# Newton iterations on packed columns, and a reordered Householder step, in an on-chip eigensolver

## The chip, the cores and the metric

The kernel runs on one core of one Trainium2 chip. The metric is device time in microseconds (us), lower is better. The engines named are TensorE (PE, its weight loads PEld), VectorE (DVE), ScalarE (ACT), GpSimd (POOL) and the queue of SyncE that issues transfers (SP). PSUM is where TensorE writes; SBUF is where everything else lives.

## The reference

The input is x, 128 x 64 x 256 float32, and one graph of 64 nodes, `adj` (64 x 64). Four graph layers follow each other, each with a residual and a layer norm. Only the first needs an eigendecomposition, of one 64 x 64 symmetric matrix:

```python
deg = jnp.sum(A, axis=0) + jnp.sum(A, axis=1) - jnp.diagonal(A)
L_norm = d_inv_sqrt[:, None] * (jnp.diag(deg) - A) * d_inv_sqrt[None, :]
_, U = jnp.linalg.eigh(L_norm)
agg = jnp.einsum('mn,bnd->bmd', U.T, features)
h = jax.nn.relu(agg @ W1 + b1)
return jnp.einsum('nm,bmd->bnd', U, h @ W2 + b2)
```

Layers 1 to 3 (a graph convolution with two batch norms, an edge attention, and two convolutions followed by LSTMs over windows of 1 to 4 nodes) are not touched by the change.

## The kernel before

`spectral_basis` makes U (and its transpose) and is over at about 523 us; the four layers follow it and cannot start without U. It has a program of its own for each engine, written by hand with semaphores; instructions run on each engine in the order in which they are written. It has two stages.

**Tridiagonal stage** (`reflect(k)` on DVE, the loops `for k in range(reflectors)` on PE and ACT, 62 steps). Step k takes column k of the matrix `mat`, makes a Householder vector v and applies it from both sides. What a step does, by the lines of the profile:
- L350 and L351 on PE put the rank-2 update of the matrix into PSUM. L494 on DVE reads its column k, adds the old matrix's column and masks it: this is `tails[:, k]`. L496 then adds the whole update to `mat`.
- L337, L339 and L341 on PE give the square sum (`square_out`), the square sum and the leading element `alpha` (`pair_out`), and the column as a row (`x_row_out`). L278 on ACT takes the square root into c(7).
- L499 to L517 on DVE are small operations on one column of 64: sign, `least`, `some`, `signed`, `size`, the vector `vecs` (L510, `v_in`), `gamma`, `inverse`, a correction to `row_half` and `minus` (L517, `minus_in`).
- L346 on PE multiplies v by the matrix (`a_v_out`), L521 and L523 on DVE make the dot product and `row_u` (`rows_in`), L282 on ACT makes `row_scaled` (`scaled_in`). The next L350 waits for the last two.
- Beside this runs the update of Q: L354 on PE (v times Q, waits `q_in`), L285 on ACT (`row_q`), L332 on PE (`q_update`), L532 on DVE.

**Merging stage** (`merge(l)` on DVE, l = 0 to 5): divide and conquer. At level l the spectrum is that of blocks of 2 << l rows; each of the 64 partitions solves its own secular equation by 14 Newton turns (L667 to L675), in which row i of `origin` (poles minus shift) and of `rest` (masses) has 64 columns. All columns outside the row's own block have mass 0. A turn is four operations on 64x64 (subtract, reciprocal, and two that also sum over the columns into `s0` and `s1`) and four on 64x1. PE and ACT have a few short matmuls and square roots between them, and from level 2 on the projection of x (L391 and L315) as filling work, four groups a level. `link` is an instruction followed by a wait for its own completion; `go` issues without waiting.

Of the kernel before, what the change touches and what calls it, by code (L numbers as in the profile page):

```python
# [22 lines left out]
N = 64  # L23
# [8 lines left out]
class Chain:  # L32
# [5 lines left out]
    def go(self, ins):  # L38

        ins.then_inc(self.sem, 1)  # L40
        self.n += 1
# [43 lines left out]
class Mem:  # L85
# [40 lines left out]
def spectral_basis(nc, m, io):  # L126
# [6 lines left out]
    with ExitStack() as ctx:  # L133
# [11 lines left out]
        row_scaled = [sb(f"row_scaled{s}", [1, N]) for s in range(2)]  # L145
        row_dot = sb("row_dot", [1, 1])
        vecs = sb("vecs", [N, N - 2])
        tails = sb("tails", [N, N - 2, 2])
        vt = sb("vt", [N, N])
        sgn_row = sb("sgn_row", [N, N])  # L150
# [1 line left out]

        heads, rhos, pick = sb("heads", [N, LEVELS]), sb("rhos", [N, LEVELS]), sb("pick", [N, LEVELS, N])
        big = [sb(f"big{i}", [N, N]) for i in range(14)]
        dup = sb("dup", [N, 2 * P])
        ps = m.ps
        tables_in = sem("tables_in")
# [8 lines left out]
        v_in, a_in, a_v_out, minus_in = sem("v_in"), sem("a_in"), sem("a_v_out"), sem("minus_in")  # L166
        scaled_in, rows_in, update_out = sem("scaled_in"), sem("rows_in"), sem("update_out")
        q_v_out, q_row_in, q_update_out, q_in = (sem(k) for k in ("q_v_out", "q_row_in", "q_update_out", "q_in"))
        sq2_in, sq2_out = sem("sq2_in"), sem("sq2_out")
        d_in, d_out, mass_in, mass_out, marks_in, marks_out = (  # L170
            sem(f"dc_{k}") for k in ("d_in", "d_out", "mass_in", "mass_out", "marks_in", "marks_out"))
# [18 lines left out]
        def c(i, w=1):  # L190
            return col[:, i:i + w]
# [8 lines left out]
        with nc.Block() as block:  # L200
# [70 lines left out]
            def _(act):  # L271

                act.wait_ge(sqrt_in, 1)
                act.activation(c(4, 2), c(2, 2), ACT.Sqrt).then_inc(sqrt_out, 1)

                for k in range(reflectors):
# [3 lines left out]
                    act.activation(row_half[:, :], ps[0:1, 512:512 + N], ACT.Copy, scale=0.5).then_inc(half_in, 1)  # L280
                    act.wait_ge(minus_in, k + 1)
                    act.activation(row_scaled[k % 2][:, :], row_half[:, :], ACT.Copy, scale=col[0:1, 24:25])\  # L282
                        .then_inc(scaled_in, 1)
                    act.wait_ge(q_v_out, k + 1)
                    act.activation(row_q[:, :], ps[0:1, 1536:1536 + N], ACT.Copy).then_inc(q_row_in, 1)  # L285

                act.wait_ge(tail_in, 1)
                act.wait_ge(bd_adj_in, 32)
# [34 lines left out]
            def _(pe):  # L323
# [6 lines left out]
                def q_update(k):  # L330
                    pe.wait_ge(q_row_in, k + 1)
                    pe.matmul(ps[0:N, 2560:2560 + N], row_scaled[k % 2][:, :], row_q[:, :], start=True, stop=True)\  # L332
                        .then_inc(q_update_out, 1)

                for k in range(reflectors):
                    pe.wait_ge(tail_in, k + 1)
                    pe.matmul(ps[0:N, 0:1], tails[:, k, 0:1].broadcast_to([N, N]), tails[:, k, 0:1], start=True, stop=True)\  # L337
                        .then_inc(square_out, 1)
                    pe.matmul(ps[0:N, 3072:3074], tails[:, k, 0:1].broadcast_to([N, N]), tails[:, k, :],  # L339
                              start=True, stop=True).then_inc(pair_out, 1)  # L340
                    pe.matmul(ps[0:1, 512:512 + N], tails[:, k, 0:1], eye, start=True, stop=True).then_inc(x_row_out, 1)  # L341
                    if k:
                        q_update(k - 1)
                    pe.wait_ge(a_in, k + 1)
                    pe.wait_ge(v_in, k + 1)
                    pe.matmul(ps[0:1, 1024:1024 + N], vecs[:, k:k + 1], mat[:, turned(k)], start=True, stop=True)\  # L346
                        .then_inc(a_v_out, 1)
                    pe.wait_ge(scaled_in, k + 1)
                    pe.wait_ge(rows_in, k + 1)
                    pe.matmul(ps[0:N, 2048:2048 + N], row_scaled[k % 2][:, :], row_u[:, :], start=True, stop=False)  # L350
                    pe.matmul(ps[0:N, 2048:2048 + N], row_u[:, :], row_scaled[k % 2][:, :], start=False, stop=True)\  # L351
# [84 lines left out]
            def _(dve):  # L436
# [42 lines left out]

                square, alpha = ps[0:N, 3072:3073], ps[0:N, 3073:3074]  # L480
                half_sign, some, least, signed, size, gamma, inverse, minus = (c(i) for i in range(17, 25))
                link(dve.tensor_copy(tails[:, :, 1], T["first"][:, 0:reflectors]))

                def reflect(k):
                    e_k, mask = T["first"][:, k:k + 1], T["from_first"][:, k:k + 1]
                    update = ps[0:N, 2048:2048 + N]

                    if k == 0:
                        tt(tails[:, k, 0:1], A[:, k:k + 1], mask, ALU.mult).then_inc(tail_in, 1)
                        dve.sem_inc(a_in, 1)  # L490
                    else:
                        dve.wait_ge(update_out, k)
                        before = mat[:, turned(k - 1)]
                        stt(tails[:, k, 0:1], update[:, k:k + 1], before[:, k:k + 1], mask, ALU.add, ALU.mult)\  # L494
                            .then_inc(tail_in, 1)
# [4 lines left out]
                    signs_made = ch.n  # L500
                    go(ts(least, square, 1e-30, None, ALU.max))
                    go(ts(some, square, 1e-28, None, ALU.is_gt))
                    dve.wait_ge(dve_step, signs_made)
                    go(ts(signed, e_k, half_sign, 2.0, ALU.mult, ALU.mult))
                    sign_made = ch.n
                    go(ts(size, alpha, half_sign, 2.0, ALU.mult, ALU.mult))
                    dve.wait_ge(dve_step, sign_made)

                    dve.wait_ge(sqrt_out, k + 2)
                    stt(vecs[:, k:k + 1], signed, c(7), tails[:, k, 0:1], ALU.mult, ALU.add).then_inc(v_in, 1)  # L510
                    dve.wait_ge(dve_step, sign_made + 1)
                    link(stt(gamma, size, c(7), least, ALU.mult, ALU.add))
                    link(dve.reciprocal(inverse, gamma))
                    dve.wait_ge(half_in, k + 1)
                    link(stt(row_half[:, k + 1:k + 2], half_sign[0:1, :], col[0:1, 7:8], row_half[:, k + 1:k + 2],
                             ALU.mult, ALU.add))
                    ts(minus, inverse, some, -2.0, ALU.mult, ALU.mult).then_inc(minus_in, 1)  # L517

                    dve.wait_ge(minus_in, k + 1)
# [67 lines left out]
                def merge(l):  # L587
# [75 lines left out]
                    link(ttr(tmp2, wts, tmp, 1.0, 0.0, ALU.mult, ALU.add, own))  # L663
                    link(tt(rest, wts, tmp2, ALU.subtract))

                    for _ in range(NEWTON):
                        link(ts(tmp, origin, mu, None, ALU.subtract))  # L667
                        link(recip(tmp2, tmp))
                        link(stt(inv, tmp2, 1.0, rest, ALU.mult, ALU.mult, accum_out=s0))
                        link(stt(tmp, inv, mu, tmp2, ALU.mult, ALU.mult, accum_out=s1))  # L670
                        at = put(stt(den, s0, 1.0, s1, ALU.add, ALU.add))
                        go(stt(num, s1, mu, own, ALU.mult, ALU.add))
                        after(at)
                        link(recip(root2, den))
                        link(tt(mu, num, root2, ALU.mult))  # L675
# [1836 lines left out]
```

## Time and the profile before

| | |
|---|---|
| median of 3 runs | 2584.87 us (2581.81 to 2585.78) |
| the profiled execution | 2582.78 us, its span 2581.0 us |
| PE / DVE / ACT / POOL busy | 81% / 64% / 42% / 11% of the span |
| DVE busy, 258 to 520 us (merging) | 234.98 of 262.00 us |
| DVE instructions, whole program | 4961 |

A time in a row counts from the start of the span. The profiled execution is 1.8 us longer than its span, and 2.1 us under the median of the runs.

### The profile page before, as it was taken

How to read it: one execution, taken by the hardware profiler on the slowest of the kernel's cores; microseconds unless marked ns; L12 is line 12 of the kernel's file. 1: busy time of each engine (PE TensorE's matmuls, PEld its weight loads, DVE VectorE, ACT ScalarE, POOL GpSimd, SP SyncE). 2: the span in 40 equal slices, each digit the busy share in tenths (PEclk: the TensorE clock that was granted, in tenths of full speed). 3: DMA queues.
4: the chain of work that ended last, by engine and by line, in shares of the span. 5: the costliest groups of instructions: out<-in, count | busy, mean ns of one | idle time of the engine just before them, and what ended most of it. 6: DMA issues, size and time to landing. Idle time of an engine off the chain costs nothing. (4 is left out here: it accounts for less than half of the span.)

```text
span 2581.0 us, 36506 instructions
## 1 busy us (share of the span) xinstructions
PE 2101.8 (81%) x12614; PEld 1196.6 (46%) x12614; DVE 1651.1 (64%) x4961; ACT 1082.7 (42%) x1984; POOL 279.3 (11%) x292
## 2 busy tenths in 40 slices
PE   5666123288988487979896998999999999999988
PEld 3443123265634344444434775444445666544446
DVE  5666988876588797676766666664455444443347
ACT  2223001014766254545444443774444444343336
POOL 0000000000066001010101111441111000000000
PEclk9999556589999598989898999999999999999999
DMA  6000000000000000000001224000000000000003
GB/s 237 1 1 1 0 33 33 1 1 1 1 1 1 27 2 1 1 1 1 1 1 33 93 83 164 0 17 0 0 0 33 0 0 0 17 0 0 0 0 131
DMA packets 20822, 59.23 MB, mean 23 GB/s; under 512 B 3731, under 2 KB 12819, under 8 KB 16339
## 3 DMA queue, kind: packets, MB, share of 16 engines
q1 hardware_dynamic: 18582, 49.22, 5.5%
q0 software_dynamic: 2112, 8.39, 0.9%
q8 instruction: 71, 1.16, 0.2%
q14 instruction: 57, 0.47, 0.1%
HBM read 42.89 MB, written 14.71 MB: 22 GB/s over the span
## 5 line engine op out<-in xcount | busy, mean ns | idle before, releaser
L2220 ACT ACTIVATE gate<-ps,lstm_bias,lstm_scale 128x512 f32<-128x512 f32 (+1 forms) x504 | 353.1, 723 | 373.9 <-PE ps L2186 352.9
L2186 PE MATMUL ps<-state,wh 128*128 128x512 f16 (+1 forms) x1728 | 322.4, 346 | 0.0
L2175 PE MATMUL ps<-T,wx 128*128 x1392 | 304.4, 377 | 0.5 <-ACTq L2228 0.5
L2175 PE MATMUL ps<-T,wx_first 128*128 x1632 | 282.0, 331 | 14.3 <-ACTq L2209 9.7
L2186 PEld LDWEIGHTS ps<-state,wh 128*128 128x128 f16 x1728 | 168.9, 98 | 147.8
L2254 DVE TENSOR_TENSOR gate<-gate 128x512 f32<-128x512 f32 (+1 forms) x72 | 44.0, 611 | 293.5 <-ACT gate L2220 285.4
L2175 PEld LDWEIGHTS ps<-T,wx_first 128*128 128x128 f16 x1632 | 156.6, 96 | 136.9 <-issue 21.7
L2175 PEld LDWEIGHTS ps<-T,wx 128*128 128x128 f16 x1392 | 133.1, 96 | 168.5 <-issue 1.0
L2285 POOL COPY T<-state 128x512 f16 (+1 forms) x144 | 122.4, 914 | 791.0 <-DVE state L2269 791.0
L2267 DVE SCALAR_TENSOR_TENSOR gate<-gate 128x512 f32<-128x512 f32 (+1 forms) x144 | 102.2, 709 | 95.0 <-ACT gate L2230 95.0
L419 PE MATMUL ps<-tab,big 64*64 64x64 f32 x12 | 2.8, 338 | 152.2 <-DVE big L687 152.2
L1274 POOL TENSOR_TENSOR l_kept<-l_kept,l_agg 128x512 f16<-128x512 f32 x64 | 80.2, 1284 | 343.9 <-DVE l_agg L1416 343.9
L2230 ACT ACTIVATE gate<-cell 128x512 f32<-128x512 f32 (+1 forms) x144 | 83.7, 581 | 78.1 <-DVE cell L2252 56.0
L1633 PE MATMUL ps<-l_w_halves,l_xt 128*128 128x260 f16 (+1 forms) x768 | 96.8, 276 | 17.5 <-DVE l_xt L1896 16.2
L763 ACT ACTIVATE X<-X,norm_shift,norm_scale 128x256 f32<-128x256 f32 x192 | 104.3, 594 | 5.7 <-DVE norm_shift L782 5.7
L1633 PEld LDWEIGHTS ps<-l_w_halves,l_xt 128*128 128x128 f16 x768 | 69.8, 98 | 54.3 <-DVE l_xt L1896 33.2
L2269 DVE TENSOR_TENSOR state<-gate,state 128x512 f16<-128x512 f32 (+1 forms) x144 | 91.6, 636 | 5.0
L1911 DVE TENSOR_SCALAR leaky<-ps 128x512 f32<-128x512 f32 x128 | 81.9, 681 | 8.5 <-PE ps L1644 8.5
L1295 PE MATMUL ps<-l_agg,l_w_halves 128*128 128x512 f16 x384 | 85.3, 379 | 0.6 <-DVE l_agg L1407 0.6
L1307 PE MATMUL ps<-l_agg,l_w_halves 128*128 128x512 f16 x256 | 77.5, 384 | 8.3 <-POOL l_kept L1274 8.3
L350 PE MATMUL ps<-row_u,row_scaled 1*64 1x64 f32 x124 | 27.4, 322 | 65.6 <-DVE row_u L523 65.6
L1788 ACT ACTIVATE leaky<-ps 128x512 f32<-128x512 f32 x128 | 69.5, 595 | 20.7 <-PE ps L1644 15.8
(498 smaller groups left out, 3803.1 us busy)
## 6 DMA issues: line engine op xcount, KB each, us to landing
split_raw<-in_l_split SPq DMA_DIRECT2D x14, 1024.0 KB, 4.8
X<-in_x POOLq DMA_DIRECT2D x4, 2048.0 KB, 23.4
x_turned<-in_x_t SPq DMA_DIRECT2D x4, 2048.0 KB, 18.5
out<-end_done SPq DMA_DIRECT2D x16, 512.0 KB, 2.9
split<-split_halves SPq DMA_DIRECT2D x6, 1024.0 KB, 4.8
wh<-split SPq DMA_DIRECT2D x3, 1024.0 KB, 4.8
wx<-split SPq DMA_DIRECT2D x2, 1024.0 KB, 6.4
l_w<-in_l_w SPq DMA_DIRECT2D x2, 512.0 KB, 10.7
```

The lines of the kernel that those rows point to most:

```text
L763: ins = nc.scalar.activation(x, x, ACT.Identity, bias=m.norm_shift[:, bass.ds(u, 1)], scale=m.norm_scale[:, bass.ds(u, 1)])
L1274: pool.tensor_tensor(low(i, h), after(i, h), high(n), ALU.subtract).then_inc(hid_low_in, 1)
L1295: mm = pe.matmul(B_PS[h], m.l1_w1[:, a, k, h * P:(h + 1) * P], agg[i % 2][:, b, k, :], start=k == 0 and a + b == 0, stop=k == 1 and a == 1)
L1633: mm = pe.matmul(bank(0 if j else query_banks[u % 2])[:, cols], xt[:, a, c, :], w_halves[:, b, c, of], start=n + c == 0, stop=n + c == 3)
L1911: ts(leaky[GATHERED[j]][:, :], bank(2 + GATHERED[j]), 0.0, None, ALU.max).then_inc(leaky_in, 1)
L2175: mm = pe.matmul(bank, w_x[:, a, k, col:col + P], x, start=k == 0 and a + b == 0, stop=t == 0 and k == 1 and a == 1)
L2186: mm = pe.matmul(gate_bank(c, q), w_h[:, a, k, col:col + P], state[last][:, b, k, 0:C], start=False, stop=k == 1 and a == 1)
L2220: ins = nc.scalar.activation(gate[c][q][:, 0:C], ps[:, (c * 4 + q) * 512:(c * 4 + q) * 512 + C], ACT.Tanh if q == 2 else ACT.Sigmoid, bias ...
L2230: nc.scalar.activation(tanh_c[c][:, 0:C], cell[:, c, 0:C], ACT.Tanh).then_inc(tanh_in, 1)
L2267: ch.link(nc.vector.scalar_tensor_tensor(h, go, HALVES_TOP, h, ALU.mult, ALU.mult))
L2269: tt(low, h, high, ALU.subtract).then_inc(state_in, 1)
L2285: ins = pool.tensor_copy(rows[:, k, :, p - 1:p - 1 + (nw - 1) * p + 1:p, bass.ds(i * (nb // 2), nb // 2), s], windows(state[(p - 1 + slot) ...
```

## The change

Two parts. In `merge(l)`, for every level but the last, `origin` is multiplied by the block mask `same`, and a reduction over the blocks folds the 64 columns of both operands onto 2 << l columns (all but the row's own block add zeros); the 14 turns then run on these.

```diff
+                    size = 2 << l
+                    poles, masses, gaps, inverses, terms = origin, rest, tmp, tmp2, inv
+                    if size < N:
+                        link(tt(tmp, origin, same, ALU.mult))
+                        poles, masses, gaps, inverses, terms = (packed[:, j, 0:size] for j in range(5))
+                        go(dve.tensor_reduce(poles, tmp.rearrange("p (b c) -> p c b", c=size), AX, ALU.add))
+                        link(dve.tensor_reduce(masses, rest.rearrange("p (b c) -> p c b", c=size), AX, ALU.add))
+
                     for _ in range(NEWTON):
-                        link(ts(tmp, origin, mu, None, ALU.subtract))
-                        link(recip(tmp2, tmp))
-                        link(stt(inv, tmp2, 1.0, rest, ALU.mult, ALU.mult, accum_out=s0))
-                        link(stt(tmp, inv, mu, tmp2, ALU.mult, ALU.mult, accum_out=s1))
+                        link(ts(gaps, poles, mu, None, ALU.subtract))
+                        link(recip(inverses, gaps))
+                        link(stt(terms, inverses, 1.0, masses, ALU.mult, ALU.mult, accum_out=s0))
+                        link(stt(gaps, terms, mu, inverses, ALU.mult, ALU.mult, accum_out=s1))
```

In the tridiagonal step, PE makes the one column that the next step needs ahead of the whole update, and the product of v with Q moves behind the next step's x_row; on ACT `row_q` moves ahead of `row_scaled`; on DVE the vector is made as `signed` x root minus `opposite`, and the end of the scalar chain is reordered.

```diff
@@ PE
                     if k:
-                        q_update(k - 1)
+                        q_product(k - 1)
                     pe.wait_ge(a_in, k + 1)
                     pe.wait_ge(v_in, k + 1)
                     pe.matmul(ps[0:1, 1024:1024 + N], vecs[:, k:k + 1], mat[:, turned(k)], start=True, stop=True)\
                         .then_inc(a_v_out, 1)
+                    if k:
+                        q_update(k - 1)
                     pe.wait_ge(scaled_in, k + 1)
                     pe.wait_ge(rows_in, k + 1)
+                    pe.matmul(ps[0:N, 3584:3585], scaled[:, :], row_u[:, column], start=True, stop=False)
+                    pe.matmul(ps[0:N, 3584:3585], row_u[:, :], scaled[:, column], start=False, stop=True)\
+                        .then_inc(column_out, 1)
...
-                    pe.wait_ge(q_in, k + 1)
-                    pe.matmul(ps[0:1, 1536:1536 + N], vecs[:, k:k + 1], mat[:, N:2 * N], start=True, stop=True)\
-                        .then_inc(q_v_out, 1)
+                q_product(reflectors - 1)
                 q_update(reflectors - 1)
@@ DVE
+                        dve.wait_ge(column_out, k)
+                        before = mat[:, turned(k - 1)]
+                        stt(tails[:, k, 0:1], ps[0:N, 3584:3585], before[:, k:k + 1], mask, ALU.add, ALU.mult)\
+                            .then_inc(tail_in, 1)
                         dve.wait_ge(update_out, k)
...
+                    dve.wait_ge(tail_in, k + 1)
+                    dve.wait_ge(sqrt_out, k + 2)
+                    go(stt(opposite[:, :], e_k, c(7), tails[:, k, 0:1], ALU.mult, ALU.subtract))
                     dve.wait_ge(pair_out, k + 1)
...
-                    go(ts(signed, e_k, half_sign, 2.0, ALU.mult, ALU.mult))
+                    go(stt(signed, alpha, 0.0, twice[:, k:k + 1], ALU.is_ge, ALU.mult))
...
-                    stt(vecs[:, k:k + 1], signed, c(7), tails[:, k, 0:1], ALU.mult, ALU.add).then_inc(v_in, 1)
+                    stt(vecs[:, k:k + 1], signed, c(7), opposite[:, :], ALU.mult, ALU.subtract).then_inc(v_in, 1)
```

`twice` is a table made once, twice the unit vectors. One semaphore (`column_out`) and three tiles are new.

The order on TensorE in one tridiagonal step, before; `row_q` and `row_scaled` rows are the Q update, `mat,vecs` rows the products with v (L346 with the matrix, L354 with Q):

```order
L337 MATMUL ps<-tails 64x1 [waits tail_in]
L339 MATMUL ps<-tails 64x2
L341 MATMUL ps<-tab,tails 1x64
L332 MATMUL ps<-row_q,row_scaled 64x64 [waits q_row_in]
L346 MATMUL ps<-mat,vecs 1x64 [waits v_in,a_in]
L350 MATMUL ps<-row_u,row_scaled 64x64 [waits rows_in,scaled_in]
L351 MATMUL ps<-row_scaled,row_u 64x64
L354 MATMUL ps<-mat,vecs 1x64 [waits q_in]
```

The same step after (L366 and L367 are the column, L345 the product with Q):

```order
L350 MATMUL ps<-tails 64x1 [waits tail_in]
L352 MATMUL ps<-tails 64x2
L354 MATMUL ps<-tab,tails 1x64
L345 MATMUL ps<-mat,vecs 1x64 [waits q_in]
L359 MATMUL ps<-mat,vecs 1x64 [waits v_in,a_in]
L340 MATMUL ps<-row_q,row_scaled 64x64 [waits q_row_in]
L366 MATMUL ps<-row_u,row_scaled 64x1 [waits rows_in,scaled_in]
L367 MATMUL ps<-row_scaled,row_u 64x1
L369 MATMUL ps<-row_u,row_scaled 64x64
L370 MATMUL ps<-row_scaled,row_u 64x64
```

The column's two matmuls now stand ahead of the update; the Q product stands between x_row and v times the matrix, where the Q update stood; the Q update stands behind v times the matrix.

The order on VectorE from the reading of the pair to the dot product and `row_u`, before; L499 to L502 read `alpha` and `square` from PSUM:

```order
L499 TENSOR_SCALAR col<-ps 64x1 [waits pair_out]
L501 TENSOR_SCALAR col<-ps 64x1
L502 TENSOR_SCALAR col<-ps 64x1
L504 TENSOR_SCALAR col<-tab,col 64x1 [waits eig_dve_step]
L506 TENSOR_SCALAR col<-ps,col 64x1
L510 SCALAR_TENSOR_TENSOR vecs<-col,tails 64x1 [waits sqrt_out,eig_dve_step]
L512 SCALAR_TENSOR_TENSOR col<-col 64x1 [waits eig_dve_step]
L513 RECIPROCAL col<-col 64x1 [waits eig_dve_step]
L515 SCALAR_TENSOR_TENSOR row_half<-col,row_half 1x1 [waits half_in,eig_dve_step]
L517 TENSOR_SCALAR col<-col 64x1 [waits eig_dve_step]
L521 ISA row_tmp,row_dot<-ps,row_half,col 1x64 [waits a_v_out,minus_in]
L521 ISA row_dot 1x1
```

And after, from `opposite` (L519) to the dot product (L548):

```order
L519 SCALAR_TENSOR_TENSOR opposite<-tab,col,tails 64x1 [waits sqrt_out,tail_in]
L521 TENSOR_SCALAR col<-ps 64x1 [waits pair_out]
L523 SCALAR_TENSOR_TENSOR col<-ps,twice 64x1
L525 TENSOR_SCALAR col<-ps 64x1
L527 TENSOR_SCALAR col<-ps,col 64x1 [waits eig_dve_step]
L530 SCALAR_TENSOR_TENSOR vecs<-col,opposite 64x1 [waits eig_dve_step]
L531 TENSOR_SCALAR col<-ps 64x1
L533 SCALAR_TENSOR_TENSOR col<-col 64x1 [waits eig_dve_step]
L536 RECIPROCAL col<-col 64x1 [waits eig_dve_step]
L539 SCALAR_TENSOR_TENSOR row_half<-col,row_half 1x1 [waits half_in]
L543 TENSOR_SCALAR col<-col 64x1 [waits eig_dve_step]
L548 ISA row_tmp,row_dot<-ps,row_half,col 1x64 [waits a_v_out,minus_in,eig_dve_step]
```

`vecs` no longer stands as the first instruction that waits for the square root, `opposite` does; the reciprocal (L536) is followed by the correction of `row_half` (L539), which no longer waits for it.

On VectorE at level 0 of the merging, after: the mask, the two reductions and one Newton turn. `big12` is `origin`, `big7` is `tmp`, `big6` is `rest`:

```order
L696 TENSOR_TENSOR big7<-big12,tab 64x64 [waits eig_dve_step]
L698 TENSOR_REDUCE packed<-big7 64x2 [waits eig_dve_step]
L699 TENSOR_REDUCE packed<-big6 64x2
L702 TENSOR_SCALAR packed<-packed,col 64x2 [waits eig_dve_step]
L703 RECIPROCAL packed<-packed 64x2 [waits eig_dve_step]
L704 SCALAR_TENSOR_TENSOR packed,col<-packed 64x2 [waits eig_dve_step]
L705 SCALAR_TENSOR_TENSOR packed,col<-packed,col 64x2 [waits eig_dve_step]
L706 SCALAR_TENSOR_TENSOR col<-col 64x1 [waits eig_dve_step]
L707 SCALAR_TENSOR_TENSOR col<-col 64x1
L709 RECIPROCAL col<-col 64x1 [waits eig_dve_step]
L710 TENSOR_TENSOR col<-col 64x1 [waits eig_dve_step]
```

What moved: the first three rows are new, and the four wide operations of a turn have 2 columns where they had 64 (4, 8, 16 and 32 at levels 1 to 4; level 5 keeps 64).

## Rows read from the trace of the kernel before

**Rows 1.** Waits, 258 to 520 us: who waits for whom, us in total, times, longest.

```profile
PE ps L419 <- DVE big L687: 152.2, 6, 33.3
```

**Rows 2.** Windows: length, busy us (count) of PE, PEld, DVE, ACT, POOL, PEclk, DMA, GB/s.

```profile
258.00:520.00 262.00, 64.58 (x354) 55.23 (x354) 234.98 (x1387) 14.27 (x32) 5.68 (x22) 0.61 0.04 17
```

**Rows 3.** Source line L494: min/median/max ns, first and last start.

```profile
L494 DVE SCALAR_TENSOR_TENSOR tails<-ps,mat,tab x61: 208/209/212, 18.7 to 247.3; 64x1 f32<-64x1 f32 x61
```

**Rows 4.** Timeline, one tridiagonal step: start us, length us, engine, line, operation.

```profile
204.80 0.44 PE L350 MATMUL ps<-row_u,row_scaled 1*64 1x64 f32 x2 [1.05 <-DVE row_u L523]
...
205.04 0.42 PE L351 MATMUL ps<-row_scaled,row_u 1*64 1x64 f32 x2
...
205.38 0.37 PE L354 MATMUL ps<-mat,vecs 64*1 64x64 f32 x2
205.49 0.21 DVE L494 SCALAR_TENSOR_TENSOR tails<-ps,mat,tab 64x1 f32<-64x1 f32 x1 [0.71 <-PE ps L351]
...
205.76 0.37 PE L337 MATMUL ps<-tails 64*64 64x1 f32 x2
...
205.99 0.35 PE L339 MATMUL ps<-tails 64*64 64x2 f32 x2
206.16 0.16 ACT L278 ACTIVATE col<-ps 64x1 f32<-64x1 f32 x1 [0.16 <-PE ps L337]
...
206.38 0.15 DVE L499 TENSOR_SCALAR col<-ps 64x1 f32<-64x1 f32 x1 [0.55 <-PE ps L339]
206.45 0.14 DVE L501 TENSOR_SCALAR col<-ps 64x1 f32<-64x1 f32 x1
...
206.57 0.47 PE L332 MATMUL ps<-row_q,row_scaled 1*64 1x64 f32 x2
...
206.83 0.20 DVE L510 SCALAR_TENSOR_TENSOR vecs<-col,tails 64x1 f32<-64x1 f32 x1
206.96 0.20 DVE L512 SCALAR_TENSOR_TENSOR col<-col 64x1 f32<-64x1 f32 x1
...
207.18 0.37 PE L346 MATMUL ps<-mat,vecs 64*1 64x64 f32 x2
207.20 0.15 DVE L513 RECIPROCAL col<-col 64x1 f32<-64x1 f32 x1
207.39 0.21 DVE L515 SCALAR_TENSOR_TENSOR row_half<-col,row_half 1x1 f32<-1x1 f32 x1
207.63 0.20 DVE L517 TENSOR_SCALAR col<-col 64x1 f32<-64x1 f32 x1
...
207.87 0.27 DVE L521 CUSTOM_DVE_ANT_0 row_tmp<-ps,row_half,col 1x64 f32<-1x64 f32 x1
...
208.18 0.27 DVE L523 SCALAR_TENSOR_TENSOR row_u<-row_half,row_dot,ps 1x64 f32<-1x64 f32 x1
...
208.60 0.44 PE L350 MATMUL ps<-row_u,row_scaled 1*64 1x64 f32 x2 [1.05 <-DVE row_u L523]
```

**Rows 5.** Timeline of DVE, one Newton turn at level 0 (272.08 begins the next).

```profile
270.06 0.25 DVE L667 TENSOR_SCALAR big<-big,col 64x64 f32<-64x64 f32 x1
270.35 0.55 DVE L668 RECIPROCAL big<-big 64x64 f32<-64x64 f32 x1
270.92 0.22 DVE L669 SCALAR_TENSOR_TENSOR big<-big 64x64 f32<-64x64 f32 x1
...
271.19 0.28 DVE L670 SCALAR_TENSOR_TENSOR big<-big,col 64x64 f32<-64x64 f32 x1
...
271.51 0.15 DVE L671 SCALAR_TENSOR_TENSOR col<-col 64x1 f32<-64x1 f32 x1
...
272.08 0.25 DVE L667 TENSOR_SCALAR big<-big,col 64x64 f32<-64x64 f32 x1
```

**Rows 6.** Timeline, a reciprocal on two columns, in the setup.

```profile
8.23 0.16 DVE L458 RECIPROCAL col<-col 64x2 f32<-64x2 f32 x1 [0.27 <-ACT col L274]
```

**Rows 7.** Timeline of DVE, a reduction over 64 contiguous columns.

```profile
253.24 0.21 DVE L544 TENSOR_REDUCE col<-big 64x1 f32<-64x64 f32 x1
```

More of the change, by code:

```diff
@@ L147, in spectral_basis @@
         vecs = sb("vecs", [N, N - 2])
+        twice, opposite = sb("twice", [N, N - 2]), sb("opposite", [N, 1])
         tails = sb("tails", [N, N - 2, 2])
@@ L274, in _, with keep_q_row @@
                 act.activation(c(4, 2), c(2, 2), ACT.Sqrt).then_inc(sqrt_out, 1)
+                def keep_q_row(k):
+                    act.wait_ge(q_v_out, k + 1)
+                    act.activation(row_q[:, :], ps[0:1, 1536:1536 + N], ACT.Copy).then_inc(q_row_in, 1)
                 for k in range(reflectors):
@@ L283, in _ @@
                         .then_inc(scaled_in, 1)
-                    act.wait_ge(q_v_out, k + 1)
-                    act.activation(row_q[:, :], ps[0:1, 1536:1536 + N], ACT.Copy).then_inc(q_row_in, 1)
+                keep_q_row(reflectors - 1)
                 act.wait_ge(tail_in, 1)
@@ L333, in q_update, with q_product @@
                         .then_inc(q_update_out, 1)
+                def q_product(k):
+                    pe.wait_ge(q_in, k + 1)
+                    pe.matmul(ps[0:1, 1536:1536 + N], vecs[:, k:k + 1], mat[:, N:2 * N], start=True, stop=True)\
+                        .then_inc(q_v_out, 1)
                 for k in range(reflectors):
@@ L347, in _ @@
                         .then_inc(a_v_out, 1)
+                    if k:
+                        q_update(k - 1)
                     pe.wait_ge(scaled_in, k + 1)
                     pe.wait_ge(rows_in, k + 1)
-                    pe.matmul(ps[0:N, 2048:2048 + N], row_scaled[k % 2][:, :], row_u[:, :], start=True, stop=False)
-                    pe.matmul(ps[0:N, 2048:2048 + N], row_u[:, :], row_scaled[k % 2][:, :], start=False, stop=True)\
+                    scaled, column = row_scaled[k % 2], slice(k + 1, k + 2)
+                    pe.matmul(ps[0:N, 3584:3585], scaled[:, :], row_u[:, column], start=True, stop=False)
+                    pe.matmul(ps[0:N, 3584:3585], row_u[:, :], scaled[:, column], start=False, stop=True)\
+                        .then_inc(column_out, 1)
+                    pe.matmul(ps[0:N, 2048:2048 + N], scaled[:, :], row_u[:, :], start=True, stop=False)
+                    pe.matmul(ps[0:N, 2048:2048 + N], row_u[:, :], scaled[:, :], start=False, stop=True)\
                         .then_inc(update_out, 1)
-                    pe.wait_ge(q_in, k + 1)
-                    pe.matmul(ps[0:1, 1536:1536 + N], vecs[:, k:k + 1], mat[:, N:2 * N], start=True, stop=True)\
-                        .then_inc(q_v_out, 1)
+                q_product(reflectors - 1)
                 q_update(reflectors - 1)
@@ L481, in _ @@
                 half_sign, some, least, signed, size, gamma, inverse, minus = (c(i) for i in range(17, 25))
+                go(ts(twice[:, :], T["first"][:, 0:reflectors], 2.0, None, ALU.mult))
                 link(dve.tensor_copy(tails[:, :, 1], T["first"][:, 0:reflectors]))
@@ L501, in reflect @@
+                    signed_at = ch.n
                     go(ts(least, square, 1e-30, None, ALU.max))
[L502 to L509 removed]
@@ L510, in reflect @@
-                    stt(vecs[:, k:k + 1], signed, c(7), tails[:, k, 0:1], ALU.mult, ALU.add).then_inc(v_in, 1)
-                    dve.wait_ge(dve_step, sign_made + 1)
-                    link(stt(gamma, size, c(7), least, ALU.mult, ALU.add))
-                    link(dve.reciprocal(inverse, gamma))
+                    dve.wait_ge(dve_step, sign_at)
+                    go(ts(size, alpha, half_sign, 2.0, ALU.mult, ALU.mult))
+                    size_at = ch.n
+                    dve.wait_ge(dve_step, signed_at)
@@ L514, in reflect @@
+                    stt(vecs[:, k:k + 1], signed, c(7), opposite[:, :], ALU.mult, ALU.subtract).then_inc(v_in, 1)
+                    go(ts(some, square, 1e-28, None, ALU.is_gt))
+                    dve.wait_ge(dve_step, size_at)
+                    go(stt(gamma, size, c(7), least, ALU.mult, ALU.add))
+                    gamma_at = ch.n
+                    dve.wait_ge(dve_step, gamma_at)
+                    go(dve.reciprocal(inverse, gamma))
+                    inverse_at = ch.n
                     dve.wait_ge(half_in, k + 1)
-                    link(stt(row_half[:, k + 1:k + 2], half_sign[0:1, :], col[0:1, 7:8], row_half[:, k + 1:k + 2],
-                             ALU.mult, ALU.add))
+                    go(stt(row_half[:, k + 1:k + 2], half_sign[0:1, :], col[0:1, 7:8], row_half[:, k + 1:k + 2],
+                           ALU.mult, ALU.add))
```

11 lines of the change are left out of this document (7 added, 4 removed).

## The prediction

> **What bounds the kernel now.** I read the slices of the page first, to see how much of the span belongs to `spectral_basis`; then the waits and the busy time of its merging stage, and two stretches of the timeline. The program up to about 523 us is one serial chain, since no layer can start without U, so each microsecond taken from that chain should come off the span whole. Which engine holds it differs by stage.
>
> In the merging stage it is VectorE. TensorE's factor matmul (L419) waits 152.2 us in its six turns, always for VectorE [rows 1], and VectorE is busy 234.98 of 262 us there, while the granted TensorE clock is 0.61, between its two levels [rows 2]. The projection that fills TensorE is done long before: 152.2/6 is 25 us of slack per level, and the largest cut below is 8 us. It stays hidden.
>
> In the tridiagonal stage the chain changes engine. L494 starts first at 18.7 and last at 247.3 us, 61 times [rows 3], so a step takes 228.6/60 = 3.81 us. In one step [rows 4] I call S the start of L350 (204.80) and T the start of L337 (205.76). Then
> - S to T, 0.96 us: two update matmuls, L494 at S+0.69, the next matmul at S+0.96. TensorE still runs L354 until 205.75, so both the tail and TensorE are ready at about T.
> - T to the next S (208.60), 2.84 us: L499 at T+0.62, L510 (`vecs`) at T+1.07, gamma T+1.20, reciprocal T+1.44, correction T+1.63, `minus` T+1.87, dot product T+2.11, `row_u` T+2.42, next update T+2.84. This is VectorE without a gap, small operations of which most wait for the one before. L346 (end T+1.79) and the square root (end T+0.56) are early.
>
> **The change: Newton turns.** Four operations of a turn get narrower. Their latencies wide [rows 5] and narrow:
> - reciprocal 0.55 at 64 columns, 0.16 at 2 [rows 6]: 0.39, over 62 columns 6.3 ns each. This is the steep one.
> - subtract with a pointer 0.25, `minus` (L517), the same form on one column, 0.20 [rows 4]: 0.05.
> - product with sum 0.22 [rows 5], L671 on one column 0.15: 0.07. With a pointer 0.28, L512 on one column 0.20 [rows 4]: 0.08.
>
> Together 0.59 us at 2 columns, of a turn of 2.02 [rows 5]. I let it fall evenly with the columns left out, (64-c)/62: 1, 0.97, 0.90, 0.77 and 0.52 for c = 2, 4, 8, 16, 32, sum 4.16. Times 14 turns: 0.59 x 4.16 x 14 = 34.4 us. The narrow rows have no sum output; if the two summing forms and the subtract keep their length, only the reciprocal's 0.39 x 4.16 x 14 = 22.7 us is left. I take the full value, as the wide summing form (0.22) is as long as other wide operations, and the accumulator read behind it is a row of its own that doesn't see the width.
>
> Packing costs, on each of five levels, one 64x64 product (0.22 + 0.03 of wait; L667 to L668 is 0.29 for 0.25 [rows 5]) and two reductions. A reduction of 64 contiguous columns is 0.21 [rows 7]; the first is not waited for. I take 0.25 + 0.15 + 0.25 = 0.65, five times 3.3 us. No row here reads with a stride and writes several columns. Below, 0.6 a level (3 us); above, each reduction twice as long, 1.1 a level (5.5 us).
>
> The Vector Engine (DVE) Microarchitecture Reference of the Trainium skill (5.2, measured stream behaviour) speaks against the packing: a port keeps its rate only on pairs of adjacent words, and steps of single words cost up to 2.5 ns a column where 1.04 is normal. By that, an estimate from this page, the ten reductions would cost 10 x 64 x 1.46 ns = 0.9 us more; no run here shows it yet.
>
> Newton in all: 34.4 - 3.3 = 31.1 us gained, bounds 17.2 (22.7 - 5.5) and 31.4.
>
> **The change: T to S.** The scalar chain, with VectorE's spacings from [rows 4] (0.07 behind an instruction without pointer, L499 to L501; 0.13 behind one with, L510 to L512; 0.24 where the next waits for its result, 0.19 for the reciprocal): the first instruction is now `opposite`, which waits for the root: T+0.56 plus 0.04, so T+0.60. Sign 0.73, `signed` 0.80, `least` 0.87, `size` 0.94, `vecs` T+1.07. That is where it stood; removing a dependence and adding an instruction cancel. Then `some` 1.20, gamma 1.27, reciprocal 1.51, the correction at once at 1.58, `minus` 1.70, dot product 1.94 for 2.11 before. **Gain 0.17 us a step.** Product of v and matrix: the Q product takes the Q update's place at T+0.81 and is shorter (0.37 for 0.47), so it goes on at T+1.42 and ends T+1.79, 0.15 before it is needed. `row_q` on ScalarE follows at about T+1.22 to 1.43, the Q update on TensorE at T+1.72 to 2.19, all in the shadow until S at T+2.67. If that cover were gone, one Q matmul (0.37) would come on the path.
>
> **The change: S to T.** TensorE now issues four matmuls in a row instead of two plus the Q product. The spacing from L350 to L351 is 0.24 [rows 4], so the column's second begins at S+0.24. Reading starts 0.39 after the start of L339, a matmul of equal small width, so the tail operation begins at S+0.63, not S+0.69, and TensorE could go on 0.27 later (L494 to L337), at S+0.90. But the update's matmuls lie in between: they begin at S+0.47 and S+0.71. The matmul behind such one, in a wait, comes 0.34 later (L351 to L354, 205.04 to 205.38). That gives S+1.05, and since the tail is the same shape as L339 behind L337 I allow a little less: S+1.02. **Loss 0.06 us a step.** Nearest bounds: S+0.90 (only the tail counts; gain 0.06) and S+1.11 (TensorE ready only when L351 has ended, S+0.66 before, 0.45 later now; loss 0.15).
>
> Net 0.11 us a step, period 3.69; 61 steps 6.7, the first step 0.17 more. At the end of the stage the last Q product comes behind four matmuls instead of two: 0.45 lost; `twice` 0.13 lost. In all **6.3 us gained**, bounds 0.9 (0.02 a step) and 14 (0.23 a step). The whole update, `a_in`, ends near S+1.35 and is needed at T+1.39: nothing. Clearing one more semaphore: nothing I can price, under 0.1.
>
> **Sum.** 31.1 + 6.3 = 37.4 us. The profiled execution took 2582.8, so 2545.4; the median of the runs is 2.1 higher, and on that scale I forecast **2547.5 us**. Behind 523 us everything shifts: its loads are issued from semaphores of the same chain, or were in place in the first 60 us.
>
> **Rivals.**
> - **The narrow forms have a floor** (0.22). For it: no row with a sum output is narrow. Against: all rows without one shrink. Newton gains 17 to 23 us, in all 18 to 29, so 2556 to 2567; middle 2561.
> - **Weights are loaded ahead** (0.10). For it: L339 follows L337 after 0.23, of which its load is hidden. Against: L354 comes 0.34 behind L351, though what it waits for is long done [rows 4]. Then T comes at S+0.90, tridiagonal gain 14 us, 2540. The Trainium skill, TensorE: Matmul & The Clock Gate (architectural detail, on queue depths), says that the queue may pull weight loads ahead of matmuls in flight, which would allow it.
> - **The gain is given back behind 523 us** (0.03): something there runs by its own time, a load for instance. The time stays within 0.2%, about 2584. Against: such loads ended in the first slices.
> - **Slower** (0.03). The Q ring closes on the path: the column's matmuls stand behind the Q update, that behind `row_q`, that behind the Q product. By my times it has 0.5 us of slack (update over at T+2.19, S at T+2.67). To be slower than before, a step must grow by 31.1/62 = 0.50 us, so the ring must come 1.1 us later than I place it (0.5 of slack, 0.5, and the 0.11 gained). Then 2588 or more. Nothing in the rows is that long.
>
> **How the numbers follow.** Forecast 0.62 with a range of its own of 2540 to 2553 (the tridiagonal bounds and the packing's lower one); floor 0.22; loads ahead 0.10; no change 0.03; slower 0.03. Two executions of one kernel differ by up to 4 us here, and under 0.2% (5 us) nothing can be told from no change. The range 2537 to 2563 holds the forecast, the loads ahead and the greater part of the floor. Faster 0.94, same 0.03, slower 0.03.
>
> **What would show it.** Right: Newton turns of about 1.43, 1.45, 1.49, 1.56, 1.71 and 2.02 us at levels 0 to 5; a reciprocal of 0.16 at level 0 and about 0.35 at level 4; 61 tail operations at a period of 3.69; the dot product at T+1.94 and T at S+1.02. Wrong: summing operations that stay at 0.22 and 0.28 on two columns; reductions over 0.4 us; a dot product that waits for TensorE (the product of v) instead of for `minus`; a column matmul that waits behind the Q update; T later than S+1.1. Where turns and steps come out as said but the span doesn't, the loss lies behind the basis.

## The result and the profile after

The changed kernel takes 2559.1 us (median of 4, 2555.6 to 2560.0) against 2583.3 (median of 4): ratio 0.9904, interval 0.9887 to 0.9921. That is 24 us faster, where 37 were forecast (2547.5, range 2537 to 2563). The profiled execution took 2560.0 us, its span 2558.2.

The end of the basis moved as much as the whole. Source line of the copy that follows the last merge and so marks the end of the basis (L727 before, started at 519.5 us):

```profile
L762 DVE COPY dup<-mat x1: 188/188/188, 494.6 to 494.6; 64x64 f32<-64x64 f32 x1
```

So 24.9 us less up to here; behind it 2063.6 us are left (2558.2 - 494.6), before 2061.5 (2581.0 - 519.5). Nothing came or went there beyond the spread of single executions (in the thirteen traces of this case what is left behind this copy lies between 2059.2 and 2065.4 us).

Source line of the tail operation, answering to [rows 3]:

```profile
L512 DVE SCALAR_TENSOR_TENSOR tails<-ps,mat,tab x61: 208/209/211, 18.9 to 249.8; 64x1 f32<-64x1 f32 x61
```

The period is 230.9/60 = 3.85 us, where 3.81 stood and 3.69 was forecast: **the tridiagonal part made the kernel slower**, by 2.5 us at the last tail. Windows, answering to [rows 2], the first one the tridiagonal stage:

```profile
15.00:250.00 235.00, 174.45 (x1215) 127.78 (x1216) 143.96 (x1037) 56.91 (x243) 0.00 (x0) 1.00 0.15 54
...
258.00:520.00 262.00, 80.12 (x448) 67.85 (x449) 219.45 (x1431) 19.47 (x47) 5.75 (x22) 0.78 0.04 17
```

The granted clock in the tridiagonal stage is 1.00 (2.4 GHz). The second window isn't the merging stage alone any more: its last 25 us, from 494.6 on, belong to the layers behind the basis, so its busy time and clock can't be set against the 234.98 and 0.61 of [rows 2] as they stand.

Waits, 258 to 495 us, answering to [rows 1] (L436 is the factor matmul, L419 before):

```profile
PE ps L436 <- DVE big L722: 127.4, 6, 26.6
```

TensorE still waits for VectorE in all six turns, 21 us each for 25 before.

Timeline of one tridiagonal step, answering to [rows 4]:

```profile
207.07 0.34 PE L366 MATMUL ps<-row_u,row_scaled 1*64 1x1 f32 x2 [0.57 <-DVE row_u L550]
...
207.27 0.35 PE L367 MATMUL ps<-row_scaled,row_u 1*64 1x1 f32 x2
...
207.48 0.45 PE L369 MATMUL ps<-row_u,row_scaled 1*64 1x64 f32 x2
...
207.66 0.21 DVE L512 SCALAR_TENSOR_TENSOR tails<-ps,mat,tab 64x1 f32<-64x1 f32 x1 [0.60 <-PE ps L367]
207.73 0.42 PE L370 MATMUL ps<-row_scaled,row_u 1*64 1x64 f32 x2
...
208.08 0.37 PE L350 MATMUL ps<-tails 64*64 64x1 f32 x2
...
208.48 0.16 ACT L285 ACTIVATE col<-ps 64x1 f32<-64x1 f32 x1 [1.90 <-PE ps L350]
...
208.75 0.21 DVE L519 SCALAR_TENSOR_TENSOR opposite<-tab,col,tails 64x1 f32<-64x1 f32 x1 [0.35 <-ACT col L285]
...
209.21 0.20 DVE L530 SCALAR_TENSOR_TENSOR vecs<-col,opposite 64x1 f32<-64x1 f32 x1
...
209.41 0.20 DVE L533 SCALAR_TENSOR_TENSOR col<-col 64x1 f32<-64x1 f32 x1
...
209.56 0.37 PE L359 MATMUL ps<-mat,vecs 64*1 64x64 f32 x2 [0.39 <-DVE vecs L530]
209.65 0.15 DVE L536 RECIPROCAL col<-col 64x1 f32<-64x1 f32 x1
209.72 0.19 DVE L539 SCALAR_TENSOR_TENSOR row_half<-col,row_half 1x1 f32<-1x1 f32 x1
209.84 0.20 DVE L543 TENSOR_SCALAR col<-col 64x1 f32<-64x1 f32 x1
...
210.17 0.27 DVE L548 CUSTOM_DVE_ANT_0 row_tmp<-ps,row_half,col 1x64 f32<-1x64 f32 x1
...
210.49 0.27 DVE L550 SCALAR_TENSOR_TENSOR row_u<-row_half,row_dot,ps 1x64 f32<-1x64 f32 x1
...
210.90 0.34 PE L366 MATMUL ps<-row_u,row_scaled 1*64 1x1 f32 x2 [0.57 <-DVE row_u L550]
```

With S = 207.07 and T = 208.08: T is S+1.01 (forecast 1.02, before 0.96), the next S is T+2.82 (forecast 2.67, before 2.84). The 0.15 that is missing stands in two places. `opposite` (L519) starts at T+0.67, 0.11 behind the end of the root (208.64), where T+0.60 and 0.04 were forecast; the dot product (L548) starts 0.33 behind the start of `minus` (L543), not 0.24, and so at T+2.09, though the product of v (L359) had ended at T+1.85. In neither place is an engine late.

Timeline of VectorE at level 0: mask, reductions and one turn, answering to [rows 5]:

```profile
271.12 0.22 DVE L696 TENSOR_TENSOR big<-big,tab 64x64 f32<-64x64 f32 x1
271.37 0.21 DVE L698 TENSOR_REDUCE packed<-big 64x2 f32<-64x64 f32 x1
271.51 0.20 DVE L699 TENSOR_REDUCE packed<-big 64x2 f32<-64x64 f32 x1
271.74 0.22 DVE L702 TENSOR_SCALAR packed<-packed,col 64x2 f32<-64x2 f32 x1
272.00 0.16 DVE L703 RECIPROCAL packed<-packed 64x2 f32<-64x2 f32 x1
272.19 0.15 DVE L704 SCALAR_TENSOR_TENSOR packed<-packed 64x2 f32<-64x2 f32 x1
...
272.39 0.21 DVE L705 SCALAR_TENSOR_TENSOR packed<-packed,col 64x2 f32<-64x2 f32 x1
...
272.64 0.15 DVE L706 SCALAR_TENSOR_TENSOR col<-col 64x1 f32<-64x1 f32 x1
...
273.22 0.22 DVE L702 TENSOR_SCALAR packed<-packed,col 64x2 f32<-64x2 f32 x1
```

The turn is 1.48 us for 2.02, the packing 0.62 (271.12 to 271.74). On average over its 14 a turn takes 1.47, 1.49, 1.52, 1.60, 1.73 and 2.02 us at levels 0 to 5, and the packing takes 0.62, 0.71, 0.72, 0.71 and 0.62 at levels 0 to 4. Groups of VectorE in the merging, and the reduction over contiguous columns ahead of it (L571): line, operation, shape, count, busy us, mean ns:

```profile
L703 DVE RECIPROCAL packed<-packed 64x32 f32<-64x32 f32 x14 | 4.8, 345 | 0.5
...
L704 DVE SCALAR_TENSOR_TENSOR packed<-packed 64x32 f32<-64x32 f32 x14 | 2.6, 183 | 0.5
...
L698 DVE TENSOR_REDUCE packed<-big 64x8 f32<-64x64 f32 x1 | 0.3, 263 | 0.0
...
L571 DVE TENSOR_REDUCE col<-big 64x1 f32<-64x64 f32 x1 | 0.2, 211 | 0.0
```

### The profile page after: what moved, and what is told of

Its sections match the earlier page's. It is cut to its first block and busy times, and to the rows that moved or that the text cites. A ratio compares the mean times of both kernels' runs of the same rounds, so it can differ in the third digit from the quotient of the medians.

```text
span 2558.2 us, 37019 instructions
## 1 busy us (share of the span) xinstructions
PE 2120.3 (83%) x12862; PEld 1229.9 (48%) x12862; DVE 1622.8 (63%) x5039; ACT 1081.8 (42%) x1984; POOL 279.1 (11%) x292
## 5 line engine op out<-in xcount | busy, mean ns | idle before, releaser
L436 PE MATMUL ps<-tab,big 64*64 64x64 f32 x12 | 2.8, 338 | 127.4 <-DVE big L722 127.4
L1691 PE MATMUL ps<-leaky,l_a 128*32 128x512 f32 x512 | 68.4, 606 | 9.2 <-DVE leaky L1946 9.2
```

## The experiments

They ask three things: do the two parts add; why does the tridiagonal step not get shorter; and what is the early column worth. Each ratio is against runs of the kernel before that were made along with it. The period is read from the first and last start of the 61 tail operations, which tells 0.01 us a step, far under what the whole time tells. Where one time stands, it is one execution and only its trace counts.

**1 and 2. One part alone.** The kernel before with the packed turns; and the changed kernel with turns on 64 columns.

```diff
@@ 1: kernel before, in merge(l)
+                    if size < N:
+                        ... the packing and the turns of the change
@@ 2: changed kernel, in merge(l)
-                        link(ts(gaps, poles, mu, None, ALU.subtract))
+                        link(ts(tmp, origin, mu, None, ALU.subtract))
...
```

> The kernel before with the packed Newton turns alone. In the trace of the changed kernel the Newton turns take 1.47, 1.49, 1.52, 1.60, 1.73 and 2.02 us at levels 0 to 5 for 2.01 before, so 31.6 us less in all, and the packing takes about 0.65 us a level, 3.3 us: 28.3 us net. The tridiagonal tail operations start 2.5 us later there at the end of the stage. Theory A (the two parts add, and the tridiagonal part costs 3): this runs 28 us faster than before, about 2555, 3 us faster than the changed kernel, and the tail operations keep a period of 3.81 us. Rival B (the rest of the missing gain lies behind the basis, since work there goes by its own time): the basis is over 28 us earlier but the whole is only 24 faster, as for the changed kernel.

> The changed kernel with the Newton turns on 64 columns again, so the tridiagonal part of the change alone. Theory A: period 3.85 us for 3.81, basis over 3 us later than before, the whole 0.1% slower, which only the trace can tell from no change. Forecast of the prediction: period 3.69, 6 us faster.

The packing alone: 2555.8 us, ratio 0.9898 (0.9880 to 0.9917). Source lines of its tail operation and of the copy behind the merges:

```profile
L495 DVE SCALAR_TENSOR_TENSOR tails<-ps,mat,tab x61: 208/210/211, 18.5 to 247.1; 64x1 f32<-64x1 f32 x61
...
L736 DVE COPY dup<-mat x1: 186/186/186, 491.5 to 491.5; 64x64 f32<-64x64 f32 x1
```

The period is (247.1 - 18.5)/60 = 3.81, as before the change. The basis is over 28.0 us earlier (519.5 before). The whole is 28.0 shorter by the medians, but its interval leaves anything from 21 to 31. The tridiagonal part alone: 2588.5, ratio 1.0017 (1.0008 to 1.0027), period (249.7 - 18.7)/60 = 3.85, the basis over 3.1 us later (the copy at 522.6). Source line of its tail operation:

```profile
L511 DVE SCALAR_TENSOR_TENSOR tails<-ps,mat,tab x61: 209/210/211, 18.7 to 249.7; 64x1 f32<-64x1 f32 x61
```

The parts add, as A said: 28.0 less and 3.1 more make the 24.9 of the changed kernel. Rival B, a loss behind the basis, would give a whole 24 us shorter, and the whole times can't exclude that. The traces do: behind the copy 2059.9 us are left here (span 2551.4), 2061.5 before, so nothing was given back there.

**3 and 9. The waits ahead of `opposite`.** One wait left out; then both kept, in the other order.

```diff
@@ 3
-                    dve.wait_ge(tail_in, k + 1)
                     dve.wait_ge(sqrt_out, k + 2)
@@ 9
-                    dve.wait_ge(tail_in, k + 1)
                     dve.wait_ge(sqrt_out, k + 2)
+                    dve.wait_ge(tail_in, k + 1)
```

> The changed kernel, but the instruction that makes opposite waits for the square root alone; the wait for its own tail is left out, as the root is made from it. In the changed kernel it starts 0.11 us behind the end of the root, where the reciprocal of the merging stage, which waits for one semaphore, starts 0.04 behind its root. Theory W (a second semaphore in front of an instruction costs 0.07 us when the last one to be met is the last one waited for, though the other was met long before): it starts 0.04 behind, and the period falls by 0.07 to 3.78. Rival R (the 0.11 is the way from ScalarE to VectorE behind a read of PSUM): nothing moves, 3.85.

> The changed kernel with both waits of opposite kept but written in the other order, the root first and the tail second. Theory O (the order decides, not the number): opposite starts 0.04 us behind the end of the root, period 3.77, as without the second wait. Rival N (the number decides): 0.11 and 3.85 as in the changed kernel.

Without the second wait the period is (244.8 - 18.6)/60 = 3.77. Source line:

```profile
L512 DVE SCALAR_TENSOR_TENSOR tails<-ps,mat,tab x61: 210/210/211, 18.6 to 244.8; 64x1 f32<-64x1 f32 x61
```

With both, the root first, the first and last tail start at 18.7 and 244.9, which makes 3.77 as well. Timeline of that kernel, root and `opposite`:

```profile
204.39 0.16 ACT L285 ACTIVATE col<-ps 64x1 f32<-64x1 f32 x1 [1.89 <-PE ps L350]
...
204.59 0.21 DVE L519 SCALAR_TENSOR_TENSOR opposite<-tab,col,tails 64x1 f32<-64x1 f32 x1 [0.28 <-ACT col L285]
```

0.04 us behind the end of the root (204.55) instead of 0.11. The order decides; the second wait costs nothing when it is written second and already met. Rival R and rival N are out.

**4. The waits ahead of the dot product.**

```diff
-                    dve.wait_ge(dve_step, half_at)
                     dve.wait_ge(minus_in, k + 1)
+                    dve.wait_ge(dve_step, half_at)
                     dve.wait_ge(a_v_out, k + 1)
```

> The changed kernel, but the three waits in front of the dot product stand in the order minus, correction of the row, product of v and matrix; the changed kernel has the correction first. There the dot product starts 0.33 us behind the start of minus, before the change, with two waits, 0.24. Theory W (what counts is how many waits stand behind the one that is met last): now two stand behind minus instead of one, the dot product starts 0.33 or up to 0.40 behind, period 3.85 to 3.92. Rival C (what counts is the number of waits in all, three for two): the same 0.33, 3.85. Rival D (the correction's wait itself is met late): it starts 0.24 behind, period 3.76.

My theory at that time (W) had the order the wrong way round, and it missed: the dot product comes earlier, period (245.6 - 18.6)/60 = 3.78. Timeline:

```profile
206.34 0.20 DVE L543 TENSOR_SCALAR col<-col 64x1 f32<-64x1 f32 x1
...
206.60 0.27 DVE L548 CUSTOM_DVE_ANT_0 row_tmp<-ps,row_half,col 1x64 f32<-1x64 f32 x1
```

0.26 behind the start of `minus`, with the same three waits. Together with 9 the rule reads: the wait written first is the cheap one to be met last. C falls, as the number of waits is the same. D's number nearly came out (0.24 and 3.76), but not its reason: in the changed kernel's step the correction ends at 209.91, `minus` at 210.04, so the correction's wait is never the late one.

**5 and 11. The same on TensorE**, in the changed kernel and in the kernel of experiment 1.

```diff
-                    pe.wait_ge(scaled_in, k + 1)
                     pe.wait_ge(rows_in, k + 1)
+                    pe.wait_ge(scaled_in, k + 1)
```

> The changed kernel, but on TensorE the two waits ahead of the column's first matmul are written with rows_in first and scaled_in second. row_u is always the later of the two. Theory W, as the two runs before left it (of several waits in front of an instruction the one written first is the cheap one to be met last; met last in another place it costs 0.07 us): the column's matmul starts 0.34 instead of 0.41 us behind the start of row_u and the period falls from 3.85 to 3.78. Rival V (this is so on VectorE alone): nothing moves, 3.85.

> The kernel before with the packed Newton turns, its tridiagonal step untouched but for the order of the two waits ahead of the update's first matmul (rows_in written first). Theory O: period 3.74 for 3.81, basis 4.5 us earlier than with the packing alone, at about 487, the whole about 2551. Rival: what the exchange gave in the changed kernel (0.06) hangs on its order of matmuls, and nothing moves: 3.81, 2555.

Changed kernel: period (246.0 - 18.7)/60 = 3.79. Timeline of `row_u` and the column's matmul:

```profile
207.33 0.27 DVE L550 SCALAR_TENSOR_TENSOR row_u<-row_half,row_dot,ps 1x64 f32<-1x64 f32 x1
...
207.65 0.37 PE L366 MATMUL ps<-row_u,row_scaled 1*64 1x1 f32 x2 [0.48 <-DVE row_u L550]
```

The start of `row_u` and that of the matmul are 0.32 us apart, for 0.41. The period falls by 0.06 only, for in this run S to T is longer than in the changed kernel, 1.04 for 1.01 on average (L367 starts 0.24 behind L366, for 0.20); why is not known. On the step of the kernel before, the same exchange of two lines gives a period of (243.1 - 18.4)/60 = 3.745 for 3.81, the basis at 487.2 for 491.5, the whole 2553.5 (ratio 0.9891, 0.9875 to 0.9908) for 2555.8. Source line of its tail operation:

```profile
L495 DVE SCALAR_TENSOR_TENSOR tails<-ps,mat,tab x61: 208/209/211, 18.4 to 243.1; 64x1 f32<-64x1 f32 x61
```

The basis came as expected; the whole gave 2.3 of the 4.3 us, and a difference of 2 us is less than these whole times can tell.

**10. One more wait in the middle.**

```diff
                     dve.wait_ge(tail_in, k + 1)
+                    dve.wait_ge(square_out, k + 1)
                     dve.wait_ge(sqrt_out, k + 2)
```

> The changed kernel with one more wait in the middle ahead of opposite, for square_out, which is met long before the root. Theory O: each wait that is written last and met last is dear once, and the one added is met early and passed early: 0.11 and 3.85, no change. Rival N (each further wait costs 0.07 by itself): 0.18 and 3.92.

Between the two theories: period (251.4 - 18.9)/60 = 3.875, 0.03 more than the changed kernel. In the trace `opposite` starts 0.13 us behind the end of the root on average, where the changed kernel has 0.11. So a wait met early isn't quite free, and not 0.07 each; theory O, which had it free, missed by this.

**6. Without the early column.**

```diff
-                    pe.matmul(ps[0:N, 3584:3585], scaled[:, :], row_u[:, column], start=True, stop=False)
-                    pe.matmul(ps[0:N, 3584:3585], row_u[:, :], scaled[:, column], start=False, stop=True)\
-                        .then_inc(column_out, 1)
@@ DVE
-                        dve.wait_ge(column_out, k)
+                        dve.wait_ge(update_out, k)
...
-                        stt(tails[:, k, 0:1], ps[0:N, 3584:3585], before[:, k:k + 1], mask, ALU.add, ALU.mult)\
+                        stt(tails[:, k, 0:1], update[:, k:k + 1], before[:, k:k + 1], mask, ALU.add, ALU.mult)\
```

> The changed kernel without the two column matmuls; the tail is read from the whole update, as in the kernel before, all the other reorderings stay. In the changed kernel the next step's first matmul starts 1.01 us behind the step's first, in the kernel before 0.96. Theory P (TensorE, with four matmuls in a row, is what the tail's matmul waits for, so the early column brings nothing and costs two issues): 0.96 again, period 3.80. Rival E (the early column does help, the tail being read 0.10 earlier): 1.06 or more, period 3.90.

Period (246.5 - 18.8)/60 = 3.795. Timeline, from the first update matmul to the tail's:

```profile
204.22 0.44 PE L366 MATMUL ps<-row_u,row_scaled 1*64 1x64 f32 x2 [0.57 <-DVE row_u L546]
...
204.92 0.21 DVE L509 SCALAR_TENSOR_TENSOR tails<-ps,mat,tab 64x1 f32<-64x1 f32 x1 [0.71 <-PE ps L367]
...
205.18 0.37 PE L350 MATMUL ps<-tails 64*64 64x1 f32 x2 [0.30 <-DVE tails L509]
```

T at S+0.96, though the tail is read at S+0.70 instead of S+0.59. In the changed kernel the tail is ready at S+0.80 (207.87) and its matmul starts at S+1.01, 0.35 behind L370. Without the column that matmul starts 0.05 behind the end of the tail (205.13), so there the tail sets T; with it the tail is ready 0.21 before the matmul starts. The column buys 0.11 us for the tail and pays two issues on the engine that reads it. Theory P holds.

**7 and 8. Put together.** The tail's wait left out as in 3, `rows_in` first as in 5, the correction of `row_half` issued between gamma and the reciprocal, so that the dot product needs no wait of its own for it, and `some` behind the reciprocal; 8 is 7 without the column.

```diff
                     go(stt(gamma, size, c(7), least, ALU.mult, ALU.add))
                     gamma_at = ch.n
+                    dve.wait_ge(half_in, k + 1)
+                    go(stt(row_half[:, k + 1:k + 2], half_sign[0:1, :], col[0:1, 7:8], ...))
                     dve.wait_ge(dve_step, gamma_at)
                     go(dve.reciprocal(inverse, gamma))
...
+                    go(ts(some, square, 1e-28, None, ALU.is_gt))
...
-                    dve.wait_ge(dve_step, half_at)
                     dve.wait_ge(minus_in, k + 1)
                     dve.wait_ge(a_v_out, k + 1)
```

> The changed kernel with the three waits put right (opposite waits for the root alone, the dot product for minus first and then the product, without a wait of its own for the correction; the column's matmul for rows_in first), and with the correction of the row issued between gamma and the reciprocal, whose completion then covers it, and some behind the reciprocal. Theory W: vecs at 1.07 behind the tail's matmul, minus at 1.71, dot product at 1.95, the column at 2.61; with 1.01 to the next tail's matmul the period is 3.62. The basis is over 61 x 0.23 = 14 us earlier than in the changed kernel, the whole about 2545, 1.5% faster than before. Rival: the waits only seemed to cost, and the product of v and the matrix (end at 1.8) or row_q takes their place: period 3.75 or more, 2553.

> The kernel above without the two column matmuls (tail read from the whole update). Theory P: 0.05 us a step less again, period 3.57, basis 3 us earlier than there, the whole about 2542. Rival E: period 3.67 or more.

Experiment 7: 2545.7 us, ratio 0.9852 (0.9835 to 0.9868), period (235.1 - 18.4)/60 = 3.61. Source line:

```profile
L512 DVE SCALAR_TENSOR_TENSOR tails<-ps,mat,tab x61: 208/210/211, 18.4 to 235.1; 64x1 f32<-64x1 f32 x61
```

Experiment 8: 2539.3 us, ratio 0.9830 (0.9812 to 0.9848), period 3.56 (18.6 to 232.1). Timeline of its step, T = 203.95:

```profile
203.95 0.37 PE L350 MATMUL ps<-tails 64*64 64x1 f32 x2 [0.30 <-DVE tails L509]
...
204.56 0.21 DVE L514 SCALAR_TENSOR_TENSOR opposite<-tab,col,tails 64x1 f32<-64x1 f32 x1 [0.53 <-ACT col L285]
...
205.02 0.20 DVE L525 SCALAR_TENSOR_TENSOR vecs<-col,opposite 64x1 f32<-64x1 f32 x1
...
205.64 0.20 DVE L538 TENSOR_SCALAR col<-col 64x1 f32<-64x1 f32 x1
...
205.88 0.27 DVE L542 CUSTOM_DVE_ANT_0 row_tmp<-ps,row_half,col 1x64 f32<-1x64 f32 x1
...
206.19 0.27 DVE L544 SCALAR_TENSOR_TENSOR row_u<-row_half,row_dot,ps 1x64 f32<-1x64 f32 x1
...
206.52 0.47 PE L366 MATMUL ps<-row_u,row_scaled 1*64 1x64 f32 x2 [0.39 <-DVE row_u L544]
```

`vecs` at T+1.07, `minus` at T+1.69, dot product at T+1.93, next update at T+2.57: the numbers that the prediction had for the scalar chain (1.07, 1.70, 1.94) and the update's matmul 0.64 behind the dot product, where 0.73 stood before [rows 4], from the order of its waits. (`some` and the correction stand elsewhere than in the forecast chain, at the same total.) Both are faster than the changed kernel, the second by about 19 us as the ratios go; it is the fastest version here.

## Why the prediction was right, and where it was wrong

**The range**: it holds the measured 2559.1 in part by luck. The forecast had a range of its own, 2540 to 2553, and the time lies 6 us above it, among the 2556 to 2567 of the floor rival. That rival's mechanism did not occur. Two other misses, a Newton gain 3 us too high and a tridiagonal part 9 us off and of the wrong sign, add up to a time that was inside only because the range had been widened for the floor.

**What bounds the kernel**: right. What came off the basis came off the whole (behind it 2063.6 us are left, 2061.5 before), and the projection stayed hidden, as TensorE still waits 21 us a level for VectorE.

**Newton turns**: mechanism right, size 3 us high. 31.1 was forecast, 28.0 measured. The term that was too large is that of the turns: 34.4 us forecast, 31.6 measured from the six turn lengths above; the packing is 3.4 where 3.3 was taken. The difference, 28.2, leaves nothing of note for anything else in the merging. The reciprocal did what its two rows said (157 ns at 2 columns, 345 at 32). The subtract stayed at 0.22, where the one-column row had led me to 0.20, and the summing forms lost 0.06 and 0.07 where I had 0.07 and 0.08. The turn is 1.48, not 1.43. The summing forms don't stay at 0.22 and 0.28: they are 0.15 and 0.21 at 2 columns, so that rival is out.

From the Trainium skill's rule on single-word steps (Vector Engine (DVE) Microarchitecture Reference, 5.2) the prediction had estimated 0.9 us for the ten reductions, and this trace has less. They are 201 to 263 ns, 2.34 us together, where ten contiguous ones at 211 (L571) are 2.11: 0.2 us. Those at 4, 8 and 16 columns take about 40 ns more each, those at 2 and 32 nothing, though all ten read single words with a step between them. The page measured its 2.5 ns a column with both sources or the destination stepping, and here it is the one source. So it is not shown that the step is what costs here.

**S to T**: right to 0.01 (1.01 for 1.02), and with it the judgement that four matmuls in a row, not the tail, set T. The loads-ahead rival, with T at S+0.90, is out: L350 comes 0.35 behind L370, though its tail had been ready for 0.21 us. That it is TensorE and not the tail is shown by experiment 6, where the tail is read later and T comes earlier.

**T to S**: this is the step that failed. The prediction gave the root 0.04 us to `opposite` (a handover read within VectorE, L513 to L515; no row of before showed it from ScalarE) and the dot product its old 0.24 behind `minus`, whatever else those instructions waited for: "removing a dependence and adding an instruction cancel", and "dot product 1.94 for 2.11 before". The order of instructions and their spacing were as I had them; `opposite` started 0.07 late and the dot product 0.09 on top of that. 0.15 us a step turned a gain of 0.11 into a loss of 0.04, over 61 steps 9 us, and the forecast gain of 6.3 us into a loss of 3.1 (experiment 2). That is outside its bounds too, which went from 0.9 to 14 us of gain: they varied S to T and left this chain as it was. Experiments 3, 9 and 4 each give one of the two back by the waits alone, and 7 and 8 reach the forecast chain. The clue stood in the trace of before: of two matmuls that wait for VectorE, L337, with one wait, starts 0.06 behind its end, and L350 and L346, with two, 0.15 [rows 4]. I had read it as TensorE's own and not asked why.

**The Q ring**: as forecast, no cost. In the step above the Q product is over at 209.18 and `row_q` at 209.42, before L359 (the product of v and the matrix) starts at 209.56, 0.15 behind the end of `vecs` as L346 did before; the Q update is over at 210.33, and the next S is 210.90.

What is open: why the wait written first is the cheap one. The order listing of the program names the wait written first as the last one in the brackets. One guess is that this one is handled together with the instruction and the others as steps of their own ahead of it; the 0.03 of a third wait (experiment 10) would fit, but no run here looks inside.

## What to carry to other kernels

When a chain of small operations hands over between engines at each step, count the waits in front of each instruction and write first the one that is met last: over 61 steps the order of two lines was worth 4 to 5 us here, and without it the rearranged step lost 3. Narrow an operation where its rows show a slope (the reciprocal, 6 ns a column), and not those where the fixed part is nearly all. An early result helps only if the engine that takes it is free then.

## What the runs showed of the hardware that was not expected

- Several waits ahead of one instruction: met last and written last, start 0.11 us behind on VectorE and 0.41 behind the start of `row_u` on TensorE; met last and written first, 0.04 and 0.32. The dot product starts 0.33 behind the start of `minus` when that wait is written second of three, 0.26 when it is written first.
- Subtract with a pointer has 220 to 233 ns from 2 to 32 columns and 246 at 64, while the same form with its input from `col` has 200 at one.
